# Self attention with a fused expert dispatch: the dispatch steps behind GpSimd's power run one loop step later

**Profile.** The page is one execution under the profiler, slowest core; times in us unless marked ns, Lnnn a source line. Parts: engine busy times, 40 slices in busy tenths (PEclk is TensorE's granted clock), DMA queues, the critical chain, the costliest instruction groups (busy, mean ns, idle before and its releaser), DMA issues. The chain is left out here.

```text
span 2034.4 us, 43308 instructions
## 1 busy us (share of the span) xinstructions
PE 1645.2 (81%) x14686; PEld 1293.1 (64%) x14686; DVE 1327.7 (65%) x4056; ACT 964.2 (47%) x1953; POOL 822.7 (40%) x1300
## 2 busy tenths in 40 slices
PE   5999976977899898988867877877767699999850
PEld 3666656956777775665644555555557689888740
DVE  4888762278777776777747665665545578888532
ACT  3766644433333333666645656555534344444310
POOL 2344443364100001212117655666544455566425
PEclk9999887978899996999987888888878799999955
DMA  6574206511000000000000000000007400000043
GB/s 204 195 254 166 72 17 216 186 40 32 3 1 1 1 0 5 7 9 9 5 1 1 2 1 1 5 7 5 6 18 219 128 15 14 16 20 20 10 137 85
DMA packets 60807, 108.72 MB, mean 53 GB/s; under 512 B 11715, under 2 KB 49620, under 8 KB 59796
## 3 DMA queue, kind: packets, MB, share of 16 engines
q1 hardware_dynamic: 54452, 93.45, 14.6%
q0 software_dynamic: 6144, 12.60, 2.0%
HBM read 89.49 MB, written 52.17 MB: 70 GB/s over the span
## 5 line engine op out<-in xcount | busy, mean ns | idle before, releaser
L711 DVE TENSOR_REDUCE parts<-PS 128x8 fp32r<-128x1024 f32 x192 | 234.6, 1222 | 120.9 <-PE PS L457 120.6
L928 ACT ACTIVATE P<-PS 128x1024 f32<-128x1024 f32 x192 | 198.0, 1031 | 134.2 <-PE PS L472 134.0
L905 ACT CAST qS<-PS 32x512 fp32r<-32x512 f32 x384 | 220.8, 575 | 9.8 <-PE PS L424 6.4
L274 POOL TENSOR_TENSOR ve<-mv,eps_t 128x1 f32<-128x1 f32 x160 | 34.1, 213 | 430.6 <-DVE mv L270 430.5
L1757 DVE SCALAR_TENSOR_TENSOR X<-PS,wt,X 128x128 f32 (+1 forms) x480 | 135.0, 344 | 46.1 <-PE PS L1600 38.3
L472 PE MATMUL PS<-qS,kS 128*128 128x512 f32 x384 | 162.8, 480 | 1.2 <-ACT P L928 1.2
L1889 ACT ACTIVATE P<-PS,w_f_b 128x512 f32<-128x512 f32 x128 | 88.0, 687 | 142.7 <-PE PS L1581 141.1
L1600 PEld LDWEIGHTS PS<-w_f_w,P 128*128 128x128 f32 x1024 | 130.0, 193 | 39.8 <-issue 27.9
L821 POOL TENSOR_TENSOR rrs<-rsq,neg_half 128x20 f32<-128x20 f32 x32 | 113.3, 3542 | 102.5 <-DVE rsq L641 102.5
L1600 PE MATMUL PS<-w_f_w,P 128*128 128x128 f32 x1024 | 141.9, 283 | 13.7 <-DVE X L1757 11.8
L424 PE MATMUL PS<-ident_r,parts 128*128 128x128 f32 x768 | 123.0, 293 | 27.2 <-issue 26.5
(11 more groups left out here) (301 smaller groups left out, 4403.5 us busy)
## 6 DMA issues: line engine op xcount, KB each, us to landing
P<-in_f_blob SPq DMA_DIRECT2D x12, 578.0 KB, 4.0
Y<-in_f_blob SPq DMA_DIRECT2D x11, 578.0 KB, 4.2
ctxT<-in_ctxT SPq DMA_DIRECT2D x128, 48.0 KB, 1.7
tok<-hs SPq DMA_DIRECT2D x46, 128.0 KB, 3.3
hs<-yo SPq DMA_DIRECT2D x46, 128.0 KB, 3.6
P<-in_f_blob SPq DMA_DIRECT2D x12, 450.0 KB, 4.3
Y<-in_f_blob SPq DMA_DIRECT2D x11, 450.0 KB, 4.3
w_f_w<-in_f_w SPq DMA_DIRECT2D x2, 1024.0 KB, 5.9
```

The costliest lines, as they stand in the source:

```text
L711: e.tensor_reduce(parts[:, it.s, 0, 8 * half:8 * half + 8, 3, 0], S_ps[:, :, :].rearrange("p i (j t) -> p (i j) t", t=T), AXX, ALU.max)\
L905: m = e.copy(qS[r, it.s % 2, :, j, :], TP[0][r, :].rearrange("p (g t) -> p g t", g=4))
L928: e.activation(P[:, it.s % 2, 8 * half:8 * half + 8, :].rearrange("p h t -> p (h t)"), ST_ps[:, :, :].rearrange("p j n -> p (j n)"), ACT.E ...
```

**Old kernel.**

- median of three runs: 2032.29 us (2027.35 to 2034.17)
- the profiled execution: 2036.24 us, its span 2034.4 us, granted clock 0.885
- busy over the span: PE 1645.2 us (81%), VectorE 1327.7 (65%), ScalarE 964.2 (47%), GpSimd 822.7 (40%)
- VectorE, maximum of the scores (L711), all three attentions: 192 times, mean 1222 ns; 120.9 us of idle time before them, nearly all ended by PE's scores (L457)
- GpSimd, power of 20 columns (L821): 32 times, mean 3542 ns
- PE, causal mask into the scores (L454): 128 times; 76.1 us of idle time before them, 73.4 of it ended by VectorE's maximum (L711)

**Computes.**

```python
def rmsnorm(x, w):
    ms = jnp.mean(x * x, axis=-1, keepdims=True)
    return w * (x * jax.lax.rsqrt(ms + EPS))
...
    h = rmsnorm(x, ln1_w)
    q = (h @ Wq + bq) ; k = (h @ Wk + bk) ; v = (h @ Wv + bv)     # 16 and 4 heads of 8
    q = rmsnorm(apply_rope(q, cos, sin), qn_w)
    k = rmsnorm(apply_rope(k, cos, sin), kn_w)
    attn = softmax(where(causal, q @ k / sqrt(8), -inf))
    out = attn @ v
    x = x + (out * sigmoid(out @ Wg + bg)) @ Wo + bo
    h2 = rmsnorm(x, ln2_w)                       # "norm" of the dispatch
    top1 = argmax(h2 @ Wr + br)                  # "logits", "choice"
    y = expert[top1](h2)                         # rows are scattered by expert first
    return x + y
```

**Modification.**

`rms` is true in the self attention's dispatch alone. There the six constants from NORM to SCATTER grow by one; STATS stays. The loop runs to `last = O + SCATTER`, so it gets one step more at its end.

```diff
-            STATS, NORM, TURN, LOGITS, SELECT, PLACE, SCATTER = 1, 2, 3, 4, 5, 7, 8
+            STATS = 1
+            NORM, TURN, LOGITS, SELECT, PLACE, SCATTER = (n + int(rms) for n in (2, 3, 4, 5, 7, 8))
```

**Estimate beforehand.** The prediction took a self attention step to be bound by a ring of waits, not an engine. With 66 us from 23 full steps, some 5 from emptying steps, less under 2 for the added step, it forecast 1967 us (1946 to 1994).

**After the run.** New time over old: 0.9544, so faster.

| | before | after |
|---|---|---|
| median | 2031.35 us (2027.35 to 2034.17, 4 runs) | 1942.78 us (1934.08 to 1946.73, 4 runs) |
| ratio | | 0.9544, 95% interval 0.9517 to 0.9571 |
| span of the profiled execution | 2034.4 us | 1932.3 us |
| granted clock over the span | 0.885 | 0.916 |
| busy PE, VectorE, ScalarE, GpSimd | 1645.2, 1327.7, 964.2, 822.7 us | 1597.6, 1342.6, 959.0, 824.1 us |

By the medians the kernel became 88.6 us faster.

A forecast was written before the change was run, and what follows sets the result against it.

The forecast's parts named there:

- The wait would go and the time would end on VectorE's wait for the scores: Self attention loop: the norm reads a power ended a step earlier, so its wait goes; VectorE then waits for the scores.
- the 4.55 us: VectorE's standstill per self attention step for GpSimd's power in front of the dispatch's norm, 121.3 us over 32 norms.
- About 2.4 us a step from the wait itself: Self attention step: 2.7 us lateness in taking the scores, less the norm's 0.29, goes; 55 us over 23 steps without better clock.
- The clock would rise as well: Full steps: with PE's idle time gone, the granted clock rises again from 0.85; the four steps before the norm had 1.00.
- A step of about 13.3 us before and of 10.4 us after: Full steps with the norm in the loop: wait and clock together save 2.9 us each, 66 us over 23.
- 5 us for the emptying steps: Emptying steps of the loop, whose waits are shorter, give some 5 us more.
- The added step at the end would cost under 2 us: Loop's end: one more step with only dispatch work, bound by its own chain anyway, adds under 2 us.
- The other side: Self attention: denser PE keeps the clock at 0.85, step about 17 us, time about 2120 us; chance of slower 0.03.

**Why the prediction was right in its mechanism and too small in its size.**

**The main cause.** The gain of 88.6 us (2031.35 to 1942.78) comes from the end of a wait: that of VectorE's dispatch norm for GpSimd's power, which stood in GpSimd's queue behind a 3.5 us power for the attention's q and k. The norm in turn held up the maximum of the scores, and that held up TensorE. The wait was 121.3 us over 32 norms before and 3.8 after. Two other kernels took it away in other ways: with the short power issued ahead of the long one and every lag as before the kernel took 1937.2 us, and with the norm alone one step later 1939.4. In all three a full step (one in which a fresh sequence still enters and the dispatch has begun; there are 23) takes 10.1 to 10.2 us, against 14.03 before.

**The wait would go and the time would end on VectorE's wait for the scores: right.** In a step of the kernel after, VectorE waits 0.95 us for the scores, and the maximum starts 0.12 us after their end (1204.03 and 1203.91). Over the full steps this wait is 20.4 us, 0.9 a step, where the forecast left about 2.1 of the 4.55 us.

**About 2.4 us a step from the wait itself: too small.** It was read from one step, in which the scores were ready 2.7 us before VectorE took them, and the norm's own 0.29 us were taken off. Over the 23 full steps before, the maximum started 3.0 us after its scores on average, because in 13 of them part of VectorE's choice of experts also stands between the norm and the maximum (0.2 us from the start of one to that of the other without it, 0.5 to 1.0 with it). The 0.29 us were not to be taken off either: the norm now runs before the scores are there. A kernel that keeps the wait but holds TensorE at the full clock, by ten useless matmuls a step in its idle time, takes 13.11 us a step, and without the wait it is 10.15. So the wait costs 2.96 us at the full clock.

**The clock would rise as well: right, and it was worth more than forecast.** The granted clock of the full steps went from 0.84 to 1.00, which is all at the higher of the two levels, 2.4 GHz, where before it went back and forth between that and 1.2 GHz: the same matmul of 512 columns took 388 to 629 ns before (median 566) and 387 to 401 after. In the four steps before the norm entered the loop the clock had been 1.00. With the wait left in place and the ten useless matmuls a step the clock was 1.00 as well, and the kernel took 2013.1 us against 2034.2. So, with the wait in place, the clock alone was worth 0.92 us a step, 21 us over 23 steps, where the forecast had some 0.5 us a step. The Trainium skill, TensorE: Matmul & The Clock Gate, "HAM oscillation — how this bites in real kernels", describes a kernel that waits for a DMA in every tile, is throttled in every tile and pays for it in every tile. This trace agrees, with a wait for VectorE instead: over the full steps TensorE waited 67.3 us for the maximum, in 23 waits, at a clock of 0.84, and with that time filled the clock stayed up.

**A step of about 13.3 us before and of 10.4 us after, so 2.9 us a step and 66 us over 23 steps: this is the term that failed.** They were 14.03 and 10.15 us in the two profiled executions, which is 3.88 us a step and 89.1 us. The step before was short by 0.73 us, which makes 17 us, and the step after was long by 0.25, which makes 6. How the 13.3 was worked out is not on record. An error of counting would explain it: from the first norm to the nineteenth it is 1395.6 - 1144.5 = 251.1 us, which is 13.95 for each of the 18 steps between them, but 13.2 if it is divided by the 19 norms. With 13.95 the same argument would have given 3.55 x 23 = 82 us, and with its 5 us for the emptying steps and 2 for the added step 1947 us, still above the measured 1942.8. The forecast of 1967 us also gives less than its own terms, for 2032.3 - 66 - 5 + 2 is 1963; no reason is stated for the 4 us between them.

**The added step at the end would cost under 2 us: right.** With the norm alone moved, and so without the added step, 58.7 us passed from the last fresh sequence to the start of the last scatter (1376.8 to 1435.5); with the whole change it was 59.5 (1374.4 to 1433.9), under 1 us more. The emptying steps, behind the last fresh sequence, gave 9.7 us in the two profiled executions where 5 were forecast.

**The other side, a clock that stays low because TensorE is packed more densely, did not come about.** TensorE's busy share rose from 77% to 91% in the full steps and the clock with it.

**What to carry to other kernels.**

When several engines walk one loop in order, look for a short operation that stands behind a long one in its engine's queue while another engine waits for it ahead of work that all need: either issue it ahead of the long one or read its result a step later. Both gave the same here, and the reordering needed no later lags. A wait on TensorE's path costs a second time where it also lowers the granted clock (here 0.92 us a step besides 2.96), so compare the clock with that of a neighbouring stretch without the wait, and take the length of a step from the distance between two starts of the same instruction, divided by the intervals and not by the instructions.

**What the runs showed of the hardware that had not been expected.**

VectorE's operations with two inputs in SBUF, the on-chip memory, became longer where they now run beside large operations of GpSimd. Two rows of the kernel before (line view: duration min/median/max in ns over the full steps):

```profile
L634 DVE TENSOR_TENSOR ra<-qkv,w_b_rope x23: 241/242/243, 1151.4 to 1459.7; 128x80 f32<-128x80 f32 x23
L635 DVE TENSOR_TENSOR ra<-qkv,w_b_rope x23: 233/234/238, 1151.6 to 1459.9; 128x80 f32<-128x80 f32 x23
```

The same rows of the kernel after:

```profile
L634 DVE TENSOR_TENSOR ra<-qkv,w_b_rope x23: 241/243/547, 1149.0 to 1372.6; 128x80 f32<-128x80 f32 x23
L635 DVE TENSOR_TENSOR ra<-qkv,w_b_rope x23: 229/494/501, 1149.1 to 1372.7; 128x80 f32<-128x80 f32 x23
```

The timeline of the kernel after shows what ran beside them:

```profile
1209.68 0.87 POOL L802 TENSOR_TENSOR parts<-qk,parts 128x128 fp32r<-128x128 f32 x2
1209.70 0.54 DVE L634 TENSOR_TENSOR ra<-qkv,w_b_rope 128x80 f32<-128x80 f32 x1
...
1210.16 0.49 DVE L635 TENSOR_TENSOR ra<-qkv,w_b_rope 128x80 f32<-128x80 f32 x1
```

The median of L635 went from 234 to 494 ns. In the kernel after it took 494 to 501 ns in the 12 steps in which it ran beside GpSimd's subtraction of 128x128 (L802), and 229 to 235 in the other 11; in 10 of these it ran beside operations of GpSimd on one column, and no lengthening shows. VectorE's busy time in the 23 full steps rose from 190.06 to 204.04 us, 0.6 us a step, for nearly the same instructions. What that costs in time is not measured; VectorE is busy for 87% of the full steps, and in the step of the chain that was read it does not appear. The Trainium skill, SBUF — State Buffer, "Who interferes with whom", says that a VectorE instruction with two inputs in SBUF contends with a GpSimd instruction that reads SBUF. This trace agrees for the 128x128 subtraction, with the two rows of L635 above; beside operations on one column it shows no such effect.
